# One block for cross-attention and feed-forward, with the first feed-forward slots between the last attention slots

### What is the reference?

```python
def xattn(x, context, mask):                       # x: layernorm of the input
    q = x @ Wq.T; k, v = split(context @ Wkv.T)    # 16 heads of 64
    sim = where(mask, q @ k.T * 64 ** -0.5, -max)
    return concat(softmax(sim) @ v) @ Wout.T + b_out
def ffn(x):                                        # x: layernorm of its input
    h = layer_norm(x, ln1_g, ln1_b) @ ternary(w1).T + b1
    h = layer_norm(gelu(h), ln2_g, ln2_b)          # exact gelu
    return h @ ternary(w2).T + b2
x = x + xattn(layernorm(x), ctx, mask)
out = x + ffn(layernorm(x))
```

### What does the change do?

The two blocks become one. The feed-forward's slot is a function `feed(f)` of each engine, f from -5 to 36. Slots -5 to 3 stand at the end of certain attention slots of steps 31, 32 and 33 (`FEED_AT`), the same ones on every engine; slots 4 to 36 follow the attention loop, written out and no longer in a hardware loop. The large feed-forward buffers lie over attention buffers (wq, xn, wk, raw_in, ctx, wv, q, k), its PSUM tiles over the scores', transposes' and projections' banks, and `units_are_over` and other waits guard the first use of each. The DMA queue's program loads the first two batches of y as step 32 begins on it, and later batches once the last batch of attention's y is stored. What each slot computes is unchanged. The diff, cut:

```diff
+FEED_AT = {(STEPS - 1, 11): -5, (STEPS - 1, 13): -4, (STEPS, 1): -3, (STEPS, 5): -2, (STEPS, 6): -1, (STEPS, 7): 0,
+           (STEPS, 8): 1, (STEPS, 12): 2, (STEPS + 1, 0): 3}
+FEED_LATER = range(4, TILES_ALL + OUT_LAG)
...
+def tile_ok(f, lag):
+    return 0 <= f - lag < TILES_ALL
...
+def stats_ok(f):
+    return -Y_LEAD <= f < TILES_ALL + STATS_LAG
+def stats_done(f):
+    return f + Y_LEAD + 1
...
+        early, late = ExitStack(), ctx.enter_context(ExitStack())
+        sbe = lambda name, shape, dt=F32: early.enter_context(nc.sbuf_tensor(name, shape, dt))
+        wq_both = sbe("wq_both", [P, HALVES, 2, DC, QUAD * DH], F32R)
...
+        early.close()
+        sbf = lambda name, shape, dt=F32: late.enter_context(nc.sbuf_tensor(name, shape, dt))
+        y_in = sbf("y_in", [P, 2, QT, D])
+        z, hn, ht_hi, ht_lo = sbf("z", [P, 2, D]), sbf("hn", [P, 2, D]), sbf("ht_hi", [P, 2, DC, P], F32R), sbf("ht_lo", [P, 2, DC, P], F32R)
+        g2_row, ht = sbf("g2_row", [P, HID]), sbf("ht", [P, 4, DC, P])
+        b1_parts = sbf("b1_parts_f", [2, HID], F32R)
+        act_out, yb = sbf("act_out", [P, 2, HID]), sbf("yb", [P, 2, QT, D])
+        out_sb = sbf("out_sb", [P, 2, QT, D])
+        gn, gm = sbf("gn", [P, 2, HID]), sbf("gm", [P, 2, HID])
+        gt_hi, gt_lo = sbf("gt_hi", [P, 2, HC, P], F32R), sbf("gt_lo", [P, 2, HC, P], F32R)
+        f_ps = s_ps[:].rearrange("p r h n -> p r (h n)")
+        h_ps, o_ps = t_ps[:, 0], t_ps[:, 1]
+        g_ps = m_ps[:].rearrange("p t (c q) -> p (t c) q", q=P)
...
+            def load_y(b):
+                if b >= 2:
+                    sp.wait_ge(z_ready, QT * (b - 1))
+                    sp.wait_ge(yb_ready, QT * (b - 1))
+                sp.dma_start(y_in[:, b % 2], y[b]).then_inc(y_in_s[b % 2], 16)
+            def store_out(b):
+                sp.wait_ge(out_ready, QT * (b + 1))
+                sp.dma_start(out[b].rearrange("(t p) d -> p t d", p=P), out_sb[:, b % 2]).then_inc(out_stored[b % 2], 16)
+            def start_feed():
+                units_are_over(sp, "q")
+                for b in range(2):
+                    load_y(b)
+                for kind, m in TILES_IN:
+                    sp.wait_ge(tile_split[kind, m], B)
+                sp.dma_start(b1_parts[:].bitcast(F32), b1_kept).then_inc(b1_in, 16)
+                units_are_over(sp, "k")
+                for dst, src in ((g1_sb[:], g1), (n1_sb[:], n1), (g2_row[:], g2.unsqueeze(0).partition_broadcast(P))):
+                    sp.dma_start(dst, src).then_inc(vec_in, 16)
             def body(at):
                 b, q = at
+                if step(at) == STEPS:
+                    start_feed()
...
             sp.dma_start(y[B - 1], y_sb[:]).then_inc(y_stored, 16)
             sp.wait_ge(y_stored, 16 * B)
             sp.wait_ge(tile_stored, 16 * 3 * STEPS)
+            for b in range(2, B + STORE_LAG):
+                if b < B:
+                    load_y(b)
+                store_out(b - STORE_LAG) if b >= STORE_LAG else None
+            for v in range(2):
+                sp.wait_ge(out_stored[v], 16 * PAIRS)
...
+            def feed(f):
+                if tile_ok(f, NORM_LAG):
+                    k = f - NORM_LAG + 1
+                    if k == 1:
+                        pool.wait_ge(vec_in, 48)
+                    pool.wait_ge(gn_ready, k)
+                    wait_for(pool, g_turned, k - 2)
+                    pool.tensor_tensor(gm[:, (k - 1) % 2], gn[:, (k - 1) % 2], g2_row[:], ALU.mult).then_inc(gm_ready, 1)
+                if stats_ok(f):
+                    if f == -Y_LEAD:
+                        pool.wait_ge(half4_set, 1)
+                    pool.wait_ge(vared, stats_done(f))
+                    pool.tensor_tensor(rstd[:, f % 2], var[:, f % 2], half4[:, 0:3], ALU.pow).then_inc(rstded, 1)
+                if tile_ok(f, -PARTS_LEAD):
+                    x = f + PARTS_LEAD
+                    pool.wait_ge(h_hi, x + 1)
+                    pool.tensor_tensor(ht_lo[:, x % 2], ht[:, x % 2], ht_hi[:, x % 2].bitcast(F32),
+                                       ALU.subtract).then_inc(h_lo, 1)
+                if tile_ok(f, -YB_LEAD):
+                    x = f + YB_LEAD
+                    v, t = x // QT % 2, x % QT
+                    if x == 0:
+                        units_are_over(pool, "kv")
+                    pool.wait_ge(y_in_s[v], 16 * (x // TILES + 1))
+                    wait_for(pool, out_ready, x - TILES + 1)
+                    pool.tensor_tensor(yb[:, v, t], y_in[:, v, t], shift_row[:], ALU.add).then_inc(yb_ready, 1)
...
+                    if (step(at), s) in FEED_AT:
+                        feed(FEED_AT[step(at), s])
             run_loop(pool, body)
+            for f in FEED_LATER:
+                feed(f)
...
+            def feed(f):
+                if tile_ok(f, TURN_LAG):
+                    x = f - TURN_LAG
+                    if x == 0:
+                        pe.wait_ge(o_copied, PER_QUAD["o"] * STEPS)
+                        pe.wait_ge(o_half, PER_QUAD["o"] * STEPS)
+                    pe.wait_ge(gm_ready, x + 1)
+                    wait_for(pe, g_lo, x)
...
+                if tile_ok(f, -H_LEAD):
+                    x = f + H_LEAD
+                    if x == 0:
+                        pe.wait_ge(taken[0], STEPS * SLOTS)
+                    pe.wait_ge(hn_ready, x + 1)
...
+                if tile_ok(f, 0):
+                    if f == 0:
+                        pe.wait_ge(exped, STEPS * SLOTS)
+                        pe.wait_ge(b1_in, 16)
+                    pe.wait_ge(h_lo, f + 1)
+                    wait_for(pe, gelued, f - 1)
...
+                if tile_ok(f, DOWN_LAG):
+                    x = f - DOWN_LAG
+                    if x == 0:
+                        pe.wait_ge(taken[1], STEPS * SLOTS)
+                    pe.wait_ge(g_lo, x + 1)
+                    wait_for(pe, out_ready, x)
...
+            def feed(f):
+                if tile_ok(f, NORM_LAG):
+                    x = f - NORM_LAG
+                    if x == 0:
+                        act.wait_ge(scored, STEPS * SLOTS)
...
+                if tile_ok(f, -H_LEAD):
+                    x = f + H_LEAD
+                    if x == 0:
+                        act.wait_ge(vec_in, 48)
+                        units_are_over(act, "k")
+                    act.wait_ge(h_turned, x + 1)
...
+                if tile_ok(f, 0):
+                    if f == 0:
+                        units_are_over(act, "kv")
+                    wait_for(act, gn_ready, f - 1)
+                    act.wait_ge(up, f + 1)
+                    act.activation(act_out[:, f % 2], f_ps[:, f % 2], ACT.Gelu,
+                                   scale=weights.scale[:, 0:1]).then_inc(gelued, 1)
...
+            def feed(f):
+                q = f % 2
+                if f == -Y_LEAD:
+                    dve.memset(mv[:], 1.0).then_inc(mv_set, 1)
+                    dve.wait_ge(mv_set, 1)
+                if tile_ok(f, OUT_LAG):
+                    x = f - OUT_LAG
+                    v, t = x // QT % 2, x % QT
+                    dve.wait_ge(down, x + 1)
...
+                if stats_ok(f - 1):
+                    dve.wait_ge(rstded, stats_done(f - 1))
+                if tile_ok(f, -Z_LEAD):
+                    x = f + Z_LEAD
+                    if x == 0:
+                        units_are_over(dve, "q")
+                    wait_for(dve, hn_ready, x - 1)
...
+                if tile_ok(f, -HN_LEAD):
+                    x = f + HN_LEAD
+                    wait_for(dve, h_turned, x - 1)
+                    normalize(hn[:, x % 2], z[:, x % 2], f, 2).then_inc(hn_ready, 1)
...
+                if stats_ok(f):
+                    if tile_ok(f, -Y_LEAD):
+                        x = f + Y_LEAD
+                        v = x // QT % 2
+                        dve.wait_ge(y_in_s[v], 16 * (x // TILES + 1))
+                        last = dve.bn_stats(y_stats[:, q], y_in[:, v, x % QT])
+                    if tile_ok(f, -Z_LEAD):
+                        dve.wait_ge(z_ready, f + Z_LEAD + 1)
+                        last = dve.bn_stats(z_stats[:, q], z[:, (f + Z_LEAD) % 2])
+                    if tile_ok(f, STATS_LAG):
+                        dve.wait_ge(gelued, f - STATS_LAG + 1)
+                        for h in range(2):
+                            last = dve.bn_stats(g_stats[:, q, h], act_out[:, (f - STATS_LAG) % 2, h * 512:(h + 1) * 512])
...
+                if tile_ok(f, TURN_LAG):
+                    x = f - TURN_LAG
+                    dve.wait_ge(g_hi, x + 1)
+                    dve.tensor_tensor(gt_lo[:, x % 2], g_ps, gt_hi[:, x % 2].bitcast(F32),
+                                      ALU.subtract).then_inc(g_lo, 1)
...
         first_stage(nc, x, b_out, w1T, w2T, b1, n2, b2, weights, xnT, y, b1_kept)
-        attention_stage(nc, x, b_out, ctxT, mask, wq, wk, wv, wo, xnT, y)
-        feedforward_stage(nc, g1, n1, g2, weights, b1_kept, y, out)
```

(159 more changed lines are left out.)

264 lines of the change are left out of this document (6 added, 258 removed).

### Where does the old version spend its time?

The page is one execution under the profiler, slowest core; times in us unless marked ns, Lnnn a source line. Parts: engine busy times, 40 slices in busy tenths (PEclk is TensorE's granted clock), DMA queues, the critical chain, the costliest instruction groups (busy, mean ns, idle before and its releaser), DMA issues. The chain is left out here.

```text
span 1982.1 us, 59019 instructions
## 1 busy us (share of the span) xinstructions
PE 1888.2 (95%) x23772; PEld 1419.1 (72%) x23772; DVE 1425.6 (72%) x2945; ACT 1412.1 (71%) x2495; POOL 1523.3 (77%) x1404
## 2 busy tenths in 40 slices
PE   2899999999999999999999999999999999938998
PEld 2677777777777777777777777777777777626887
DVE  4576777777777777777777777777777776638996
ACT  2677777777777777777778777877777777616675
POOL 1677887788777877788878877888778777527886
PEclk8999999999999999999999999999999999969999
DMA  5533333343333333343433333433233332010100
GB/s 158 128 84 73 100 79 105 84 108 84 96 83 82 95 105 84 98 105 79 111 97 98 76 90 79 118 85 104 72 97 93 91 77 71 23 43 33 54 32 33
DMA packets 151589, 168.81 MB, mean 85 GB/s; under 512 B 77814, under 2 KB 100598, under 8 KB 151068
## 3 DMA queue, kind: packets, MB, share of 16 engines
q1 hardware_dynamic: 151276, 164.97, 32.1%
q0 software_dynamic: 48, 0.13, 0.1%
HBM read 63.33 MB, written 17.83 MB: 41 GB/s over the span
## 5 line engine op out<-in xcount | busy, mean ns | idle before, releaser
L612 POOL TENSOR_SCALAR probs<-probs,rinv 128x1024 f32<-128x1024 f32 x512 | 596.6, 1166 | 301.6 <-DVE rinv L926 296.8
L919 DVE CUSTOM_DVE_ANT_0 s_ps<-s_ps,mask_bias 128x1024 f32<-128x1024 f32 x512 | 630.6, 1232 | 148.5 <-PE s_ps L702 135.9
L857 ACT ACTIVATE probs<-s_ps,low 128x1024 f32<-128x1024 f32 x512 | 568.3, 1110 | 0.4 <-DVE low L919 0.4
L717 PE MATMUL m_ps<-pt,v_sb 128*64 128x512 f32 x2048 | 471.8, 603 | 0.9 <-DVE pt L888 0.9
L701 PE MATMUL s_ps<-k_hi,q_both 64*128 64x512 f32 x1024 | 442.3, 432 | 4.8 <-POOL k_lo L617 2.8
L702 PE MATMUL s_ps<-k_hi,q_both 64*128 64x512 f32 x1024 | 442.4, 432 | 0.0
L888 DVE COPY pt<-t_ps 128x512 f32<-128x512 f32 x512 | 350.2, 684 | 108.0 <-PE t_ps L685 97.9
L685 PEld LDWEIGHTS t_ps<-ident,probs 64*128 64x128 f32 x8192 | 314.0, 139 | 113.3 <-issue 104.6
L685 PE MATMUL t_ps<-ident,probs 64*128 64x64 f32 x8192 | 346.2, 224 | 7.5 <-DVE pt L888 4.9
L828 ACT ACTIVATE pt<-t_ps 128x512 f32<-128x512 f32 x512 | 305.9, 598 | 59.7 <-PE m_ps L717 44.1
L717 PEld LDWEIGHTS m_ps<-pt,v_sb 128*64 128x64 f32 x2048 | 136.9, 138 | 262.9 <-issue 262.0
(11 more groups left out here) (141 smaller groups left out, 3905.8 us busy)
## 6 DMA issues: line engine op xcount, KB each, us to landing
q_both<-q_both SPq DMA_DIRECT2D x128, 256.0 KB, 3.7
wq_both<-wq_both SPq DMA_DIRECT2D x64, 256.0 KB, 4.9
wk_both<-wk_both SPq DMA_DIRECT2D x128, 128.0 KB, 3.1
wv_both<-wv_both SPq DMA_DIRECT2D x64, 256.0 KB, 4.2
raw_w<-in_wq SPq DMA_DIRECT2D x32, 256.0 KB, 5.0
raw_w<-in_wk SPq DMA_DIRECT2D x32, 256.0 KB, 4.2
raw_in<-in_ctxT SPq DMA_DIRECT2D x32, 256.0 KB, 4.5
raw_w<-in_wv SPq DMA_DIRECT2D x32, 256.0 KB, 3.5
```

Source lines behind the costliest of these rows:

```text
L612: pool.tensor_scalar(tile, tile, rinv[:, t:t + 1], 1.0, ALU.mult, ALU.mult).then_inc(normed, 1)
L717: last = pe.matmul(out, now[:, g, 2 * j + r], chunk, start=j == 0, stop=j == QT - 1)
L857: act.activation(probs[:, t % (2 * QT)], s_ps[:, t % 2], ACT.Exp, bias=low[:, t:t + 1], scale=-1.0, accum_out=rowsum[:, t:t + 1]).then_inc ...
L919: dve.tensor_tensor_reduce(out=tile, in0=tile, in1=bias, scale=1.0, scalar=LARGEST, op0=ALU.add, op1=ALU.min, accum_out=low[:, s:s + 1]).t ...
```

### What were the times without the change?

| | before |
|---|---|
| median of 3 runs | 1984.15 us (1981.92 to 1984.71) |
| profiled execution, time | 1983.9 us |
| profiled execution, span | 1982.1 us |
| busy: TensorE (PE) / its weight loads | 95% / 72% |
| busy: VectorE (DVE) / ScalarE (ACT) / GpSimd (POOL) | 72% / 71% / 77% |
| mean granted TensorE clock | 0.981 |

### What happened to the run time?

The edit saved 0.83% of the run time.

The changed kernel took 1966.97 us (median; 1964.71 to 1968.08) beside 1983.04 us for the kernel before: a ratio of 0.9917, 95% interval 0.9900 to 0.9934, 16.1 us less, with an interval that lies wholly below 1. The profiled execution took 1966.52 us with a span of 1964.7 us, 17.4 less than before; the mean granted clock is 0.985.

What follows compares the result with a forecast made beforehand. No engine was taken to bound the seam: it is a chain. 35.8 - 6 - 2 - 1 = 27 us less gave 1957 us, 8 times in 10 between 1948 and 1967; faster 0.95, same 0.03, slower 0.02.

Steps and rivals of the forecast that it cites:

- The mechanism: Seam: leading slots beside attention's drain, first up projection right behind the last product with the values; up to 35.8 us less.
- the third load of y: Third batch of y, loaded only behind y's last store: store and load took 7.9 us, mostly hidden; costs 1 us.
- a hole of 14.6 us: Between fourth and fifth up projections, 1802.96 to 1817.54 against some 6 us for a tile; hides most of the load.
- 35.8 us: Seam, from the last product's end (1745.78) to the first up projection (1781.60): the most the change takes away.
- 2 us for feed-forward slots in attention and a transpose ahead of that product: Step 31: slots -5 and -4 load VectorE, busy 4.88 of 5 us, and a transpose precedes the last product; costs 2 us.
- the output projections, put at 6 us: Two output projections with evacuations, 12.5 us of chain before, stand between the first up projections; cost perhaps 6 us.
- The way to a slower kernel: Attention's drain: nine interleaved slots' round trips, 28 us, plus 7.9 us for the load; time near 1985 us; slower 0.02.

### Why was the prediction right in direction and too large in size?

The forecast was 27 us less (1957 us, eight times in ten 1948 to 1967); the measurement is 16.1 us less, 1966.97 us. That it lies 0.03 us inside the range is luck, as the four executions took 1964.71 to 1968.08 us.

**The mechanism holds.** At the seam the kernel before was a serial chain: output projection, store of y, load, five leading slots in which VectorE and GpSimd wait for each other. The main cause of the gain is that these slots and the first tiles now run beside attention's drain. With the same merged block and buffers, but every feed-forward slot behind the attention loop, the kernel took 1980.3 us (ratio to before 0.9982, 0.9969 to 0.9994); with the slots interleaved it takes 1967.0 us (0.9917, 0.9900 to 0.9934). Of the 16 us some 13 are the interleaving and some 3 the merging alone, which takes 8.0 us of store and load out of the way and in its trace ends attention 5.0 us later. The first up projection moved from 1781.60 to 1751.86 us.

What the prediction did not count is TensorE's clock. In the kernel before the granted clock was 0.50 (1.2 GHz) from 1750 to 1785 us, after TensorE had been busy 0.78 of the 5 us before; in the changed kernel it was 1.00 from 1750 to 1760, after 5 busy us of 5, and 0.50 to 0.86 in the windows from there to 1785. The first two matmuls of an up projection take 0.71 us together at 1.00 (tile 0) and 1.20 at half the clock (tile 4). How much of the interleaving's gain is the clock no run separates.

**The term that failed most: the third load of y, put at 1 us.** The changed DMA queue's program loads the third batch of y only behind the last store of attention's y, and VectorE waits 5.2 us for it in slot 3; tiles 3 and 4 start 11.4 us apart, where the kernel before had 6.1, a loss of 5.3 us. With this load alone moved ahead of that store VectorE no longer waits, the two tiles stand 4.8 us apart, and the kernel took 1960.4 us, 6.5 less. The prediction held that the pipeline's filling had left a hole of 14.6 us there, "between the fourth and fifth up projections", that would hide the load. It read this hole between two up projections that follow each other in the chain of waits (1802.96 and 1817.54). But that chain passes from engine to engine: the two are tiles 4 and 6, and tile 5 at 1809.93 is left out. By the timeline the kernel before has no such hole: its tiles 3, 4 and 5 start at 1796.55, 1802.67 and 1809.93.

**The second: attention itself ended later.** The prediction took 35.8 us, from the end of attention's last product with the values, at its old time, to the first up projection, less 2 us for feed-forward slots in attention and a transpose ahead of that product. That gives 33.8; 29.7 us came. The product ended at 1750.27 instead of 1745.78 us, and the first up projection stands 1.6 us behind it. The product began 5.0 us later, and the traces put that in five parts. The first of the 128 such products starts 2.7 us later, where TensorE's granted clock from 40 to 88 us is 0.74 instead of 0.88; this is no fixed price of the change, as a second trace of the kernel before starts it 1.3 us later too, at 0.80. One wait of TensorE for VectorE's normalization of x, where the batch changes, adds 0.6 us; a trace has 0 to 5 of these, and the kernel before has 0 in one trace and 2 in the other. The buffers' new addresses go with 1.3 us: without these waits the way from the first to the 125th product took 1620.2 and 1620.6 us in the kernel before, 1621.7 with the two old blocks and only the buffers moved, and 1621.6 to 1621.9 in all five merged kernels. The two feed-forward slots in attention's last full step add 1.4: that stretch took 24.3 to 24.8 us in the four traces with them and 22.9 to 23.3 in the four without, so the 2 us put on the slots were about right. The last stretch is 1.0 shorter. These parts are read from single traces. With only the buffers moved the time shows nothing clear of noise (ratio 1.0004, 0.9995 to 1.0013); why some matmuls of the scores take 389 ns there instead of 385 is open.

**The term that was right: the output projections, put at 6 us.** They gave back 6.8 us between tiles 0 and 3. Not through their matmuls, which take 2.0 and 2.9 us, but through program order: GpSimd forms their input only behind its slots -1 and 0, and ScalarE copies the first projection out only behind the gelu of tile 2. GpSimd's split of the output weights, which stands in the same queue, does not decide it: with that split moved forward, GpSimd waited 1.6 us for VectorE instead, the projections began no sooner, and the time was 1965.2 us (0.9908, 0.9892 to 0.9925), not to be told from the changed kernel. With the first up projections put behind the output projections the kernel took 1971.4 us (0.9937, 0.9922 to 0.9952), since TensorE then waits 6.9 us for GpSimd with nothing to fill the time.

**The way to a slower kernel did not come about.** It would have added every interleaved slot's round trip, 28 us for nine, to attention's drain. The two slots in attention's last full step cost 1.4 us. In the drain VectorE and GpSimd had time to spare: GpSimd waits 7.3 us for slot -2's variance while the last transposes of attention run, and from 1740 to 1745 us VectorE is busy 2.8 of 5.

The losses add up: 29.7 us won at the first up projection, 6.8 given back at the output projections, 5.3 at the load, leave 17.6; the spans differ by 17.4. Beside the forecast of 26.8 that is 4.1 less at the first up projection, 0.8 more at the output projections and 4.3 more at the load.

### What carries over to other kernels?

When two stages are merged, put the loads of the next stage in the DMA queue's program ahead of every wait that belongs to the end of the stage before, not only the first loads: one load behind a late store can hold an engine, and through it all others. Interleaving pays where each engine's program has slack at the place, and whatever stands behind the inserted work in the same engine's program is delayed as well; follow it there. Read a pipeline's distances from the timeline of one instruction, tile by tile: the chain of waits is a path through engines and skips tiles. And when two traces end a stage at the same time, compare the stretch in which an edit stands before calling the edit free: here a cost of 1.4 us was hidden by waits that come and go between executions.

### What did the runs show of the hardware that was not expected?

A normalization on VectorE that usually takes 0.41 us took 2.42 us in slot 5 of the changed kernel, exactly while GpSimd multiplied; its timeline:

```profile
1791.88 2.39 POOL L677 TENSOR_TENSOR gm<-gn,g_row 128x1024 f32<-128x1024 f32 x1 [2.48 <-ACT gn L1060]
1792.01 2.42 DVE L1180 TENSOR_SCALAR z<-y_in,f_mv,f_rstd 128x256 f32<-128x256 f32 x1
```

It began 0.13 us behind GpSimd's start and ended 0.16 us behind its end. The profiled execution of the kernel before has the same (2.42 us at 1809.53), a second trace of it does not: there the instruction began 0.9 us ahead of GpSimd's and took 0.41 us. In the eight traces, the five in which it starts 0.09 to 0.13 us behind GpSimd's instruction show 2.42 to 2.45 us, the three in which it starts 0.9 to 1.0 us ahead 0.41 to 0.51. From tile 5 to tile 6 are 7.2 to 7.4 us in the five and 5.7 in the three. So a shift of one microsecond between two engines can cost or save 1.5 us while the pipeline fills. The Trainium skill, "SBUF — State Buffer", section "Who interferes with whom", states that VectorE in a two-port mode and GpSimd exclude each other on a shared port pair for a whole instruction, whichever starts first. These traces agree for the case that GpSimd starts first; they show neither the other order with an overlap nor the mode in which VectorE ran.
